# Moving seven expert steps within the tail of a fused attention and mixture-of-experts kernel

## What was changed

The table of the late slots says how many slots follow each of the seven late pieces: the probabilities of tile 62, those of tile 63, the last value products, the projection, the root, the norm and the router of the last chunk. It goes from 2, 1, 1, 0, 1, 0, 2 to 0, 0, 2, 0, 3, 0, 2. Seven slots stay seven. The code that reads the table is the same in every engine's queue.

```diff
 SLOTS = FT + 3
 SLOTS_IN = {7: (0, 0, 0, 2), 8: (1, 1, 1, 1), ...
-SLOTS_LATE = (2, 1, 1, 0, 1, 0, 2)
+SLOTS_LATE = (0, 0, 2, 0, 3, 0, 2)
```

## The computation

```python
mod = (silu(c) @ wmod)                      # sa, ca, ga, sb, cb, gb, each (8, 1, 128)
ga, gb = sign(ga) * max(|ga|, 0.25), sign(gb) * max(|gb|, 0.25)
h = layernorm(x) * (1 + ca) + sa            # x: (8, 512, 128)
# attention: 16 heads of 8, causal; only the 32 largest scores of a query are kept
q, k, v = (h @ Wq.T + bq), (h @ Wk.T + bk), (h @ Wv.T + bv)
scores = causal(q @ k.T / sqrt(8))
attn = softmax(keep_top_32(scores))
x = x + ga * ((attn @ v) @ Wo.T + bo)
h = layernorm(x) * (1 + cb) + sb
# 8 experts, hidden 176, top 2 by biased softmax score, and one shared expert
s = softmax(h @ gate_w.T)
rw = s at the two largest of (s + gate_b), 0 elsewhere
e = silu((h @ w1 + b1) * (h @ w3 + b3)) @ w2 + b2         # per expert
x = x + gb * (sum(rw * e) + shared_expert(h))
```

## Where the time went without the edit

| what | value |
|---|---|
| median of 3 runs | 241.89 us |
| span of the profiled execution, slowest core | 240.0 us (the cores: 236.7 to 240.0) |
| TensorE busy | 218.1 us (91%) |
| VectorE busy | 213.2 us (89%) |
| ScalarE busy | 163.4 us (68%) |
| GpSimd busy | 130.7 us (54%) |
| TensorE's granted clock, 204 to 240 us | 1.00 of full |

### Profiler output for the unedited kernel

How to read it: one execution, slowest core, us unless ns; L and a number is a source line. 1 busy time by engine, 2 the same in 40 slices (tenths; PEclk the granted TensorE clock), 3 DMA queues, 4 the chain that set the end, 5 groups by cost and what they waited for, 6 DMA issues and landing times. The chain is left out here.

```text
span 240.0 us, 5568 instructions; the slowest of 8 cores (236.7 to 240.0 us)
## 1 busy us (share of the span) xinstructions
PE 218.1 (91%) x1642; PEld 193.4 (81%) x1642; DVE 213.2 (89%) x867; ACT 163.4 (68%) x515; POOL 130.7 (54%) x259
## 2 busy tenths in 40 slices
PE   7998999899979999999997998979997898897996
PEld 6986787789758888797877886977896897896895
DVE  3589999999999999999999999999999999603684
ACT  2346887767756995877875979766744788554471
POOL 3821999954403766253973666873703686548100
PEclk9999999999999999999999999999998899999999
DMA  4792000000000000000000000000000000000000
GB/s 117 171 290 80 1 1 3 1 4 1 0 0 3 1 3 1 3 0 0 1 4 0 4 11 0 4 0 0 4 0 0 15 1 0 3 0 1 3 11 11
DMA packets 3635, 4.53 MB, mean 19 GB/s; under 512 B 643, under 2 KB 3213, under 8 KB 3606
## 3 DMA queue, kind: packets, MB, share of 16 engines
q1 hardware_dynamic: 3174, 3.87, 5.9%
q10 hardware_dynamic: 432, 0.31, 0.5%
HBM read 3.92 MB, written 0.26 MB: 17 GB/s over the span
## 5 line engine op out<-in xcount | busy, mean ns | idle before, releaser
L572 DVE MATCH_REPLACE8 WORK<-TOPV,WORK 128x48 f32<-128x48 f32 (+29 forms) x180 | 76.5, 432 | 0.0
L564 DVE MAX8 TOPV<-WORK 128x8 f32<-128x48 f32 (+29 forms) x180 | 70.8, 436 | 0.0
L1071 PE MATMUL pO<-VX,PT 128*128 128x128 f32 x320 | 46.6, 278 | 0.7
L1028 PE MATMUL pS<-KT,QB 128*128 128x128 f32 (+24 forms) x116 | 40.2, 428 | 4.7 <-ACT S L800 3.4
L1071 PEld LDWEIGHTS pO<-VX,PT 128*128 128x128 f32 x320 | 40.9, 192 | 2.0 <-ACT PT L835 1.9
L1059 PE MATMUL pT<-minus_ident,WORK 128*128 128x128 f32 x252 | 37.2, 279 | 1.4 <-ACT WORK L827 1.2
L471 POOL TENSOR_TENSOR rsum<-ORAW,minus_one 128x4 f32<-128x4 f32 x15 | 15.2, 1012 | 40.4 <-ACT ORAW L840 40.4
L491 POOL TENSOR_TENSOR fu<-fa,fc 128x128 f32<-128x128 f32 x39 | 17.9, 458 | 31.6 <-ACT fc L902 26.7
L1059 PEld LDWEIGHTS pT<-minus_ident,WORK 128*128 128x128 f32 x252 | 32.4, 193 | 3.2 <-ACT WORK L827 2.9
L835 ACT ACTIVATE PT<-pT 128x128 f32<-128x128 f32 (+3 forms) x64 | 27.9, 437 | 10.1 <-PE pT L1059 8.8
L800 ACT ACTIVATE S<-pS 128x80 f32<-128x80 f32 (+29 forms) x58 | 23.4, 404 | 12.7 <-PE pS L1029 12.7
(11 more groups left out here) (175 smaller groups left out, 452.0 us busy)
## 6 DMA issues: line engine op xcount, KB each, us to landing
w_w<-in_w SPq DMA_DIRECT2D x3, 832.0 KB
w_wmod_cols<-in_wmod_cols ACTq DMA_DIRECT2D x2, 128.0 KB, 4.0
xres<-in_x SPq DMA_DIRECT2D x4, 64.0 KB, 2.9
out<-osum SPq DMA_DIRECT2D x4, 64.0 KB, 1.5
xin<-in_x SPq DMA_DIRECT2D x1, 192.0 KB, 5.0
w_wmod_rows<-in_wmod_rows SPq DMA_DIRECT2D x1, 128.0 KB
xin<-in_x SPq DMA_DIRECT2D x1, 64.0 KB, 2.7
w_ident<-in_ident SPq DMA_DIRECT2D x1, 64.0 KB, 3.3
```

Source lines behind the costliest of these rows:

```text
L564: dve.max(TOPV[:, slot, k, 8 * r:8 * r + 8], src[:, slot, k, 0:n]).then_inc(s["search"], 1)
L572: dve.match_replace(out=WORK[:, slot, k, 0:n], in_to_replace=TOPV[:, slot, k, 8 * r:8 * r + 8], in_values=src[:, slot, k, 0:n], imm_value= ...
L1028: pe.matmul(bank[:, 0:wide], QB[:, j, :, :], KT[:, g, 0:wide], start=True, stop=False)
L1071: ins = pe.matmul(pO[:, VW * k:VW * k + VW], PT[:, H % 2, P * c:P * c + P], VX[:, c, k % NG, :], start=c == 0, stop=c == blocks - 1)
```

## Measured

About level: a run takes 0.41% more time than it did.

The changed kernel takes 243.06 us (median of 20 runs) beside 242.25 us for the kernel before in the same comparison: ratio 1.0041, interval [1.0024, 1.0058]. It is slower by 0.4%, which is 0.99 us of 242.25 (0.58 to 1.41 us); the medians are 0.81 us apart. One of the 20 runs of the changed kernel (256.09 us, the cores of one die at a granted clock of 0.86 to 0.87) counts in its median and not in the ratio.

A forecast was written before the change was run, and what follows sets the result against it. The prediction took TensorE, held in queue order by GpSimd's last outputs ahead of the tail, to set the pace to the end: 241.9 + 1.5 = 243.4 us, between 241.6 and 244.8 us.

The forecast's parts named there:

- GpSimd's late outputs: Ahead of the tail's first up products: TensorE's in-order queue waits for GpSimd's last output, making the tail 1.5 us late.
- The gain that was seen and not had: Last chunk: value product at about 213.45 us instead of 216.14, projection and norm nearly 2 us earlier, logits still late.
- the tanh of a late GpSimd product: Between root and norm: three steps hold ScalarE, in order, for this tanh near 222.5 us, delaying the logits.
- The other side: Tail: GpSimd's backlog fits the norm's waits, the norm's gain of about 1.8 us carries, 240.1 us; no separate chance given.
- GpSimd's end: Last expert steps: GpSimd starts at 215.98 us and, without the earlier waits, ends at about 225.0 us.
- late inputs: GpSimd's last expert steps before the change: perhaps 0.3 us lost to these, besides 0.60 us waiting for the norm's variance.
- the start of the tail: After GpSimd's last output at 225.05 us: two down-product passes and biases, about 0.7 us, give 225.9 us, 1.5 us late.
- "unbroken": From the tail's first up products at 224.44 us to the routing transpose at 227.77: TensorE runs without gaps, shift stays.
- the logits: Behind the last chunk's norm: some 0.5 us late rather than 1.8 us early, because ScalarE is held in order.
- the late start alone: GpSimd's last expert steps: first step 2.68 us later on TensorE, so GpSimd starts at 215.98 us and ends about 225.0.

## Afterwards

### Why the prediction was right, and which of its terms were off

Times marked "counted" are from the transpose of tile 62's selected exponentials, behind the search, where both kernels still do the same (209.88 us in the trace before, 209.79 us after).

**Direction, mechanism and size.** The prediction said 243.4 us, 1.5 us over the kernel before, because TensorE would wait for GpSimd's late outputs, with the largest chance on a change within 1%. Measured were 243.06 us against 242.25 us, ratio 1.0041 [1.0024, 1.0058], 0.8 us by the medians and 1.0 us by the ratio.

**The main cause.** GpSimd's part of the last expert steps (four products, five weighings and the root, 8.75 us with no wait over 0.17 us) starts later and ends later, and TensorE, which keeps the order of its queue, waits for it with the down products that stand ahead of the tail. Counted, GpSimd ends at 14.91 us instead of 13.32. From tile 62's transpose to the routing transpose TensorE has the same work (16.01 and 16.04 us busy) and 0.94 us more idle time, and behind it both kernels take the same time. Shown by taking GpSimd work away: with five additions of 0.30 us left out the changed kernel fell to 241.99 us, ratio 0.9998, and the tail started 1.11 us earlier; the same cut in the old order brought no gain (242.56 us, ratio 1.0025).

**The gain that was seen and not had.** The prediction saw that the value products would come 2.7 us earlier, and that this would not carry. Both were right: the last one starts at about 213.4 us instead of 216.14, the normed rows are ready 1.8 us earlier, and the transpose that takes them starts at 222.69 us instead of 222.40. The wait that stopped it was another than the one named. The prediction had ScalarE held by the tanh of a late GpSimd product; that tanh ended at 222.60 us, and what came last was TensorE's own queue, where the down product of the third step behind the root stands ahead of the transpose and waited 1.60 us for GpSimd. Putting two of these steps behind the router freed the norm, but GpSimd got its last inputs later, and the kernel took 247.52 us. The other side that the prediction named, 240.1 us if GpSimd worked off its backlog in the norm's waits, did not come: between its start and its end GpSimd had no wait over 0.17 us.

**Mis-sized: GpSimd's end.** The prediction had 225.0 us, counted 15.1; it was 14.91. It took 0.9 us out for waits; 1.15 us went (9.90 less 8.75). It put 0.3 us down to late inputs, but that was one instruction of 0.74 us instead of 0.46, beside one of VectorE. It left out that one of three gaps of 0.17 us ahead of a product goes, since the root now stands there.

**Mis-sized: the start of the tail.** The prediction added two passes of the down product and the biases, 0.7 us, to 225.05 and wrote 225.9 us, 1.5 us late; the sum is 225.75. From GpSimd's end to the tail's first up product the trace has 0.77 us. Counted, the tail starts at 15.68 us instead of 14.56, so 1.12 us late.

**Wrong: "unbroken" to the routing transpose.** The prediction took the shift at the tail's start as the shift at the end. In the chain before, one pair of passes took 0.43 us where its neighbours took 0.22 (at 226.22 us): 0.21 us of wait ahead of the tail's fifth tile. After the change it is gone (0.22 us at the same place), so 1.12 us late at the first up product is 0.91 us late at the routing transpose.

**Mis-sized: the logits.** Said 0.5 us late, measured 0.32 (13.72 instead of 13.40 us, counted). This did not set the time, since the last down products waited for GpSimd in any case.

**Half of the explanation: the late start alone.** The prediction derived the late end from the late start. The sum holds, but the start is only one of two bounds that meet, and the sum came out because the other gives the same end here, which is luck. With one step put back in front, GpSimd started 2.75 us earlier and ended where it did, at 243.18 us for the kernel (ratio 1.0053): the 5.3 us from the root to the end of what is queued behind it hold as well. With one step less behind the root and the late start kept, nothing was gained either (242.70 us, ratio 1.0046). With both the kernel took 241.85 us, ratio 0.9999.

### What to carry to other kernels

When a slot of a software pipeline is moved, ask for each engine of the slot, not only for the one that looks busy, when its first input comes and how much of its queue stands behind the next thing that others need. An engine with long idle stretches can set the end if the idle time lies ahead of its work: here GpSimd, 54% busy over the span, waited 8.22 us and then had 8.75 us to do in one piece. And where one bound is lifted without effect, look for a second of the same height before the theory is dropped.

### What was not expected of the hardware

**The norm's scaling on VectorE takes 0.33 to 0.47 us, by what GpSimd does beside it.** The same 128x128 instruction, first in the kernel before, then in the changed one:

```profile
221.94 0.30 POOL L497 TENSOR_SCALAR ft<-ft 128x128 f32<-128x128 f32 x1
222.00 0.35 DVE L613 TENSOR_SCALAR xn<-x,meanvar,rstd 128x128 f32<-128x128 f32 x1 [0.67 <-POOL rstd L484]
```

```profile
219.97 0.45 POOL L491 TENSOR_TENSOR fu<-fa,fc 128x128 f32<-128x128 f32 x1
220.04 0.47 DVE L613 TENSOR_SCALAR xn<-x,meanvar,rstd 128x128 f32<-128x128 f32 x1 [0.67 <-POOL rstd L484]
```

On all eight cores it took 0.34 or 0.35 us before and 0.47 us after the change. In each case it started 0.05 to 0.07 us after an instruction of GpSimd and ended 0.08 to 0.11 us after that one's end. In the kernel before with GpSimd's last five additions left out a GpSimd tensor_tensor took the neighbour's place, and the scaling took 0.47 us there too, 0.12 us more on the critical chain. The earlier chunks of the kernel before show it beside a GpSimd instruction that works on four columns, and with GpSimd idle:

```profile
63.23 1.01 POOL L471 TENSOR_TENSOR rsum<-ORAW,minus_one 128x4 f32<-128x4 f32 x1 [2.93 <-ACT ORAW L840]
63.30 0.33 DVE L613 TENSOR_SCALAR xn<-x,meanvar,rstd 128x128 f32<-128x128 f32 x1
...
173.70 0.33 DVE L613 TENSOR_SCALAR xn<-x,meanvar,rstd 128x128 f32<-128x128 f32 x1
```

The Trainium skill, SBUF — State Buffer, section Who interferes with whom, has VectorE and GpSimd share a pair of SBUF ports; a tensor_scalar that runs in a 2-port mode and meets a GpSimd instruction that started first is blocked until that one is done. The trace agrees beside the 128x128 instructions of GpSimd, with these 0.35 and 0.47 us, and differs at 63.30 us, where 0.33 us ended 0.61 us ahead of GpSimd's instruction. Whether this tensor_scalar runs in a 2-port mode no run here shows.

**A pause of TensorE cost more than its length.** With two of the three steps between root and norm moved behind the router (247.52 us) TensorE was busy for 0.52 of 1.50 us and 0.76 of the next 2.00 us; its granted clock then stood at 0.50 until about 232.3 us and was back at 1.00 from 232.5 us. Two passes of an up product took 0.43 us there instead of 0.22. The waits of 1.60 and 0.53 us in the changed kernel left the clock at 1.00. The Trainium skill, TensorE: Matmul & The Clock Gate, section What's actually happening, tells of two levels, 1.2 and 2.4 GHz, of which an idle TensorE gets the lower. The windows of this run agree in the levels (0.50 and 1.00), and TensorE was not wholly idle before it fell.
